# Low halves of R's mix on VectorE, with new places for split roots, one-hot rows, input transposes and tail squares

**Profile.** One profiled execution on the slowest core, in us unless ns is written; L12 is line 12 of the kernel. 1 busy time (PEld: TensorE's weight loads), 2 busy tenths in 40 slices (PEclk: granted clock), 3 DMA queues, 4 the chain that ended last, 5 costly groups with the idle time before them and its releaser, 6 DMA issues.

```text
span 3048.5 us, 40818 instructions
## 1 busy us (share of the span) xinstructions
PE 2695.5 (88%) x12356; PEld 2115.8 (69%) x12356; DVE 2206.0 (72%) x3617; ACT 1814.0 (60%) x3735; POOL 1726.5 (57%) x1004
## 2 busy tenths in 40 slices
PE   5699989999998999888999898999888999889984
PEld 4577777777776777777777776777776777777763
DVE  6667777667777668787667786677776677776764
ACT  5456665566655666555666655666655665556545
POOL 4445665564665555755555655556655556655543
PEclk9899999999999999999999999999999999999986
DMA  7333333333333333433333333333333333333310
GB/s 260 111 125 125 138 132 118 118 131 125 138 124 118 117 126 136 138 104 125 121 134 138 129 106 125 124 125 138 138 111 124 125 124 138 124 124 113 122 70 28
DMA packets 93642, 380.11 MB, mean 125 GB/s; under 512 B 7058, under 2 KB 7698, under 8 KB 60948
## 3 DMA queue, kind: packets, MB, share of 16 engines
q1 hardware_dynamic: 93460, 378.41, 35.4%
HBM read 336.44 MB, written 41.94 MB: 124 GB/s over the span
## 4 chain that ended last, share of the span: by engine, by line
PE 33%; DVE 29%; issue 17%; POOL 10%; ACT 9%; DVEq 1%; ACTq 0%; DMA 0%; POOLq 0%; SPq 0%
DVE acc L1235 7%; PE proj_ps L959 6%; PE proj_ps L960 6%; PE proj_ps L961 6%; PE head_ps L1133 4%; DVE raw_mix L1223 3%; POOL x L491 3%; ACT junk L597 3%; ACT xf L676 2%; DVE va L1229 2%; DVE tg L1260 2%; POOL mix_lo L477 2%; PE turn_ps L1137 2%; DVE xf L1384 2%; PE head_ps L973 2%
## 5 line engine op out<-in xcount | busy, mean ns | idle before, releaser
L959 PE MATMUL proj_ps<-mix_hi,w_slot 128*128 128x512 f32 x2048 | 900.9, 440 | 10.3 <-POOL mix_lo L477 10.3
L960 PE MATMUL proj_ps<-mix_lo,w_slot 128*128 128x512 f32 x2048 | 850.0, 415 | 0.0
L961 PE MATMUL proj_ps<-mix_hi,w_slot 128*128 128x512 f32 x2048 | 844.8, 413 | 0.0
L477 POOL TENSOR_TENSOR mix_lo<-raw_mix,mix_hi 128x1024 fp32r<-128x1024 f32 x256 | 640.5, 2513 | 338.9 <-ACT mix_hi L622 338.9
L498 POOL TENSOR_TENSOR head_rs<-head_ve,mhalf 128x64 f32<-128x64 f32 x32 | 337.6, 10549 | 614.9 <-DVE head_ve L1264 614.9
L959 PEld LDWEIGHTS proj_ps<-mix_hi,w_slot 128*128 128x128 f32 x2048 | 416.4, 203 | 116.3 <-issue 25.8
L960 PEld LDWEIGHTS proj_ps<-mix_lo,w_slot 128*128 128x128 f32 x2048 | 412.8, 202 | 103.0 <-issue 15.1
L961 PEld LDWEIGHTS proj_ps<-mix_hi,w_slot 128*128 128x128 f32 x2048 | 410.4, 200 | 102.7
L1223 DVE SCALAR_TENSOR_TENSOR raw_mix<-dx,vec,xnT 128x512 f32<-128x512 f32 x512 | 448.0, 910 | 37.1 <-POOL mix_lo L477 33.2
L622 ACT ACTIVATE mix_hi<-raw_mix 128x1024 fp32r<-128x1024 f32 x256 | 264.3, 1062 | 224.4 <-DVE raw_mix L1223 217.5
L1235 DVE TENSOR_TENSOR_SCAN acc<-decay,carry,va 128x512 f32<-128x512 f32 x128 | 255.2, 1994 | 9.1
(11 more groups left out here) (183 smaller groups left out, 5453.0 us busy)
## 6 DMA issues: line engine op xcount, KB each, us to landing
w_slot<-w_stream SPq DMA_DIRECT2D x250, 1024.0 KB, 5.0
xa<-x SPq DMA_DIRECT2D x32, 1024.0 KB, 7.9
x<-x SPq DMA_DIRECT2D x32, 1024.0 KB, 5.3
out<-x SPq DMA_DIRECT2D x32, 1024.0 KB, 4.3
w_stream<-w_slot SPq DMA_DIRECT2D x2, 2048.0 KB, 9.6
w_plain<-w_proj SPq DMA_DIRECT2D x3, 1024.0 KB, 7.2
w_stream<-o_hi SPq DMA_DIRECT2D x2, 1024.0 KB, 4.9
w_stream<-o_lo SPq DMA_DIRECT2D x2, 1024.0 KB, 4.9
```

The lines of the kernel that those rows point to most:

```text
L477: pool.tensor_tensor(mix_lo[q % 2][:, cs, :], raw_mix[p][:], mix_hi[q % 2][:, cs, :].bitcast(F32), ALU.subtract).then_inc(lo_done[q], 1)
L959: pe.matmul(proj_ps[m][:], weight[:, m, 0, cols], hi, start=(c == 0), stop=False)
L960: pe.matmul(proj_ps[m][:], weight[:, m, 0, cols], lo, start=False, stop=False)
L961: last = pe.matmul(proj_ps[m][:], weight[:, m, 1, cols], hi, start=False, stop=(c == C - 1))
```

**Starting point.**

- median of three runs: 3049.36 us (3049.08 to 3050.34)
- the profiled execution: its own time, and the span in the trace: 3050.32 us, 3048.5 us
- busy: TensorE, VectorE, ScalarE, GpSimd: 88%, 72%, 60%, 57%
- chain that ended last, by engine: TensorE 33%, VectorE 29%, issue 17%, GpSimd 10%, ScalarE 9%
- mean granted clock of TensorE: 0.935
- granted clock at 1480 to 1490, 1490 to 1500, 1500 to 1510, 1510 to 1520, 1520 to 1530 us: 1.00, 0.82, 0.84, 0.85, 0.98
- VectorE busy in the five stretches of 10 us from 1500 to 1550 us: 3.64, 9.77, 9.89, 10.00, 9.86 us
- in the step read: one-hot, split-root and first input transposes on TensorE start at: 1498.56, 1517.06, 1533.37 us
- one projection matmul follows the next after, at full clock / behind a wait: 0.23 / 0.43 us
- the product and addition into `va` with u (L1238) at 1515.82 us: 0.75 us

**Reference program.**

```python
xn = layernorm(x); shifted = roll(xn, 1, axis=1)
mix = lambda m, W, b: (m*xn + (1-m)*shifted) @ W.T + b
g, r, k, v = mix(mg, Wg, bg), mix(mr, Wr, br), mix(mk, Wk, bk), mix(mv, Wv, bv)
acc = scan(lambda a, kv: decay*a + kv, k*v)      # decay = exp(-exp(w)), along the tokens
rw = r * (acc + u*k*v)
x = x + layernorm((sigmoid(g) * norm_in_each_of_16_heads(rw)) @ Wo.T + bo)
xf = layernorm(x)
cluster = argmax(curve(xf @ cluster_sigs.T)); tile = argmax(curve(xf @ sigs.T)[cluster])
comp = tanh(gelu(xf @ w1 + b1) @ w2 + b2)
hh = relu(comp @ spline_w1[tile] + spline_b1[tile])
mag = hh @ spline_w2[tile] + spline_b2[tile]
y = xf + mag * directions[tile] * scale
x = x + layernorm(layernorm(y) * gamma + beta)
```

**Change tried.** GpSimd no longer writes the low halves of R's mix; VectorE does, by a new function of the same form, behind `magnitude`; GpSimd's first root of `e` goes behind the low halves of the first two head chunks. On VectorE `head_halves` and the first two chunks of GATE's mix stand ahead of `key_value(0)`, `directed(e, 0)` goes behind `key_value(2)`, `key_value(3)` behind GATE's last mix chunks, and two `gate_centered` go to later links of the curve. On TensorE the one-hot transposes go behind `project(V, 3)` and their tables behind `project(K, 0)`; the split roots' transposes go from behind `project(K, 2)` to behind `project(K, 1)`, with the first two directions behind them; the spread stands between `project(K, 2)` and `project(K, 3)`; the input's transposes come one projection chunk later. ScalarE takes the squares of `e`'s first two groups later, and in the tail squares the output rows 2 and 3 ahead of V's second high half, row 2 also ahead of `squares_first(h, 0)`. No arithmetic is changed.

```diff
@@ -497,18 +497,15 @@
...
                                        ALU.pow).then_inc(head_rs_done, 1)
-                if do_proj:
-                    low_part(s, R, 0)
-                    low_part(s, R, 1)
                 if do_mix:
                     root_input(a)
-                if do_end:
-                    root("d", e, 0)
                 if do_proj:
...
                     low_heads(h, 1)
+                if do_end:
+                    root("d", e, 0)
                 if do_proj:
@@ -772,22 +769,22 @@
...
                     act.activation(rsT[0:2 * H, :], head_ps[1][0:2 * H, :], ACT.Copy).then_inc(rsT_done, 1)
+                if do_mix:
+                    norm_input(a, 0)
+                    norm_input(a, 1)
+                if do_proj:
+                    high_part(s, GATE, 0)
+                if do_norm:
+                    high_heads(h, 0)
+                    high_heads(h, 1)
+                if do_mix:
+                    norm_input(a, 2)
+                    norm_input(a, 3)
                 if do_end:
...
                     close_squares("d", e, 0)
-                if do_mix:
-                    norm_input(a, 0)
-                    norm_input(a, 1)
-                if do_proj:
-                    high_part(s, GATE, 0)
-                if do_norm:
-                    high_heads(h, 0)
-                    high_heads(h, 1)
-                if do_mix:
-                    norm_input(a, 2)
-                    norm_input(a, 3)
                 if do_proj:
@@ -823,13 +820,13 @@
...
                 if do_norm:
+                    squares_out(h, 2)
                     squares_first(h, 0)
-                if do_mix:
-                    high_part(a, V, 1)
-                if do_norm:
-                    squares_out(h, 2)
                     squares_out(h, 3)
                     close_squares("b", h, 1)
+                if do_mix:
+                    high_part(a, V, 1)
+                if do_norm:
                     normalise_first(h, 0, e if do_end else None)
@@ -1038,6 +1035,8 @@
...
                     last.then_inc(var_done, 1)
+                if do_proj:
+                    project(s, V, 3)
                 if do_end:
@@ -1047,7 +1046,7 @@
...
                 if do_proj:
-                    project(s, V, 3)
+                    project(s, K, 0)
                 if do_end:
@@ -1057,13 +1056,7 @@
...
                 if do_proj:
-                    project(s, K, 0)
                     project(s, K, 1)
-                if do_end:
-                    directions_group(e, 0)
-                    directions_group(e, 1)
-                if do_proj:
-                    project(s, K, 2)
                 if do_norm:
@@ -1071,12 +1064,16 @@
...
                     last.then_inc(rs_turned, 1)
-                if do_proj:
-                    project(s, K, 3)
+                if do_end:
+                    directions_group(e, 0)
+                    directions_group(e, 1)
+                if do_proj:
+                    project(s, K, 2)
                 if do_norm:
...
                 if do_proj:
+                    project(s, K, 3)
                     project(s, R, 0)
@@ -1088,14 +1085,13 @@
...
                     project(s, R, 2)
+                    project(s, R, 3)
                 if do_mix:
...
                 if do_proj:
-                    project(s, R, 3)
+                    project(s, GATE, 0)
                 if do_mix:
                     turn_groups(s, a, e if do_end else None, (2, 3))
-                if do_proj:
-                    project(s, GATE, 0)
                 if do_norm:
@@ -1222,6 +1218,13 @@
...
                                          xnT[:, c, 0:T], ALU.mult, ALU.add).then_inc(raw_done[q], 1)
+
+            def low_part(s, q, p):
+
+                dve.wait_ge(hi_done[q], 2 * s.n + p + 1)
+                cs = slice(2 * p, 2 * p + 2)
+                dve.tensor_tensor(mix_lo[q % 2][:, cs, :], raw_mix[p][:], mix_hi[q % 2][:, cs, :].bitcast(F32),
+                                  ALU.subtract).then_inc(lo_done[q], 1)
 
@@ -1406,8 +1409,8 @@
...
                         mix_chunk(s, R, {4: 1, 7: 2, 10: 3}[k])
-                    if do_norm and k in (2, 6):
-                        gate_centered(h, {2: 2, 6: 3}[k])
+                    if do_norm and k in (5, 8):
+                        gate_centered(h, {5: 2, 8: 3}[k])
                     if do_end:
@@ -1417,25 +1420,28 @@
...
                 if do_proj:
+                    low_part(s, R, 0)
+                    low_part(s, R, 1)
+                if do_norm:
+                    head_halves(h)
+                if s.least == 0:
+                    low_weights(GATE)
+                if do_proj:
+                    mix_chunk(s, GATE, 0)
+                    mix_chunk(s, GATE, 1)
                     key_value(s, 0)
...
                 if do_norm:
-                    head_halves(h)
-                if do_end:
-                    directed(e, 0)
-                if s.least == 0:
-                    low_weights(GATE)
-                if do_proj:
-                    key_value(s, 2)
-                    mix_chunk(s, GATE, 0)
-                    mix_chunk(s, GATE, 1)
-                if do_norm:
                     normalise(h, 0)
...
                 if do_proj:
-                    key_value(s, 3)
+                    key_value(s, 2)
+                if do_end:
+                    directed(e, 0)
+                if do_proj:
                     mix_chunk(s, GATE, 2)
                     mix_chunk(s, GATE, 3)
+                    key_value(s, 3)
                 if do_norm:
```

More of the change, by code:

```diff
@@ L790, in body @@
                     norm_input(a, 3)
+                if do_end:
+                    for g in range(2):
+                        act.wait_ge(y_done, G * e.n + g + 1)
+                        square_row("d", e, g, xf[:, g, :])
+                    close_squares("d", e, 0)
                 if do_proj:
@@ L825, in body @@
                 if do_norm:
+                    squares_out(h, 2)
                     squares_first(h, 0)
+                    squares_out(h, 3)
+                    close_squares("b", h, 1)
                 if do_mix:
@@ L829, in body @@
                 if do_norm:
-                    squares_out(h, 2)
-                    squares_out(h, 3)
-                    close_squares("b", h, 1)
                     normalise_first(h, 0, e if do_end else None)
@@ L1419, in body @@
                 if do_proj:
-                    key_value(s, 0)
-                    key_value(s, 1)
+                    low_part(s, R, 0)
+                    low_part(s, R, 1)
                 if do_norm:
                     head_halves(h)
-                if do_end:
-                    directed(e, 0)
                 if s.least == 0:
@@ L1428, in body @@
                 if do_proj:
-                    key_value(s, 2)
                     mix_chunk(s, GATE, 0)
                     mix_chunk(s, GATE, 1)
+                    key_value(s, 0)
+                    key_value(s, 1)
                 if do_norm:
```

**Predicted.** TensorE's mid-step waits set the pace, VectorE is the next limit. Gains of 3.8 and up to 1.5 us, 5.3 together, were cut to about 3.2 us a step: times 31 about 99 us, so 2950 us, between 2895 and 3012.

**After the run.** Run time went up by 6.7%.

The changed kernel takes 3255.18 us (median of four runs, 3249.42 to 3255.69) against 3049.22 us: a ratio of 1.067, with an interval of 1.0653 to 1.069. It is slower by 206 us, 6.6 us for each of 31 steps. The profiled execution has a span of 3253.6 us and a mean granted clock of 0.891, where it was 0.935.

The account below looks back on a forecast made before the run.

Parts of the forecast that it names:

- The residual rows then find VectorE late: Tail on VectorE: key-value chain ends only about 2 us earlier, so the 5.3 us gain is cut to about 3.2.
- The slack of 0.74 us: Slack read for the residual rows on VectorE, taken as the reason they would find VectorE late.
- The fourth V chunk fills the one-hot wait, TensorE reaches the end of K's second chunk about 5 us earlier: TensorE, mid-step: V's fourth chunk fills the one-hot wait (66.3 us over 32 steps); K's second chunk ends near 1505 us.
- One wait of 4 to 5 us stays, since the power ends only at 1509.3 us: TensorE before the split roots' transposes: they are asked for earlier, so a 4 to 5 us wait stays, slow clock behind.
- The gain up to the transposes: TensorE: split roots' transposes start near 1510 instead of 1517 us, with 3.3 us more work behind them: 3.8 us won.
- The slow clock behind this wait: TensorE behind the wait for the split roots: the slow clock was forecast to stay.
- The later input transposes save up to 1.5 us more: TensorE's wait for the routed output (45.1 us over 32 steps): up to 1.5 us more saved, if VectorE keeps up.
- the two low halves cost VectorE: VectorE takes on both low halves from GpSimd: about 2.3 us, by the subtraction of the same size.
- less slow work was left on VectorE: VectorE loses work slowed beside GpSimd's 5.46 us; one row shows 2.71 us for work of 0.75; 3.3 us for all.
- The strongest way to the other side: VectorE, full from 1510 to 1550 us, gets more work and stays slowed: 1.5 us more a step, 3096 us; slower 0.08.

**Why the prediction was wrong.**

I forecast 2950 us, between 2895 and 3012, and the kernel took 3255.

**The main cause was left out of the sum.** The reordering on ScalarE's tail, which squares the output rows 2 and 3 ahead of V's second high half, was described but given no price. Put alone into the kernel before, it makes 3254.9 us of 3049.3, as much as the whole slowdown. GpSimd works in a fixed order and has V's second low half ahead of the root for those rows; the low half now starts later than the root's input is ready, so the root comes 3.35 us late in place of 0.85. TensorE then waits 2.7 us (3.3 us in the changed kernel) for the last normalised rows in place of 1.2, and its clock falls from 2.4 to 1.2 GHz for the 12 us of the scores and hidden products: 6.94 and 5.65 us in place of 3.69 and 3.65. With the wait filled by unused matmuls, the reordering costs 47 us in place of 205, and the changed kernel takes 3086.9 us in place of 3255.2. So some four fifths of the slowdown go with the clock, the rest with the later rows. The other moves make the tail late too: with ScalarE's old order put back, the changed kernel still took 3124.8 us, 75 more than the kernel before.

**"The residual rows then find VectorE late": the wrong engine, and the wrong kind of price.** The rows of the tail did come later, but not for VectorE. It stood idle for GpSimd's root longer than before (all rows, before and then after):

```profile
DVE x L1280 <- POOL rs_b L459: 142.7, 64, 6.4
```

```profile
DVE x L1283 <- POOL rs_b L459: 214.6, 64, 6.4
```

The slack of 0.74 us that I read belongs to the first pair of rows; ahead of the last pair, for which TensorE waits, VectorE was idle 3.21 us before the change and 4.66 after. I also took microseconds off the gain for the tail one for one. A wait of TensorE was worth more than its length here: the products behind it run at half pace. With the old tail order in the changed kernel the mean wait was 2.0 us against 1.2, and the clock fell in 18 of 32 steps; the time was 3124.8 us. The Trainium skill, in "TensorE: Matmul & The Clock Gate" (HAM oscillation — how this bites in real kernels), describes a kernel in which the idle gaps of TensorE make its clock fall again each time, so that the next compute starts slow. The traces agree with it on what follows a wait; but the waits of that kernel are longer than the 2.7 us here, so the page alone didn't say that this tail would fall.

**"The fourth V chunk fills the one-hot wait, TensorE reaches the end of K's second chunk about 5 us earlier": it was 0.8 to 1.6 us.** Counted from the start of the variance products, that end came after 16.1 us (1588.75 to 1604.87) in place of 16.9 (1584.89 to 1601.80) or, in the step that the forecast read, 17.7 (1492.35 to 1510.05). The wait did go, from 66.3 to 6.1 us in all. But I had counted on the half clock behind it to go as well. In the kernel before, the clock fell as that wait began (0.62 from 1588.5 to 1589.0, with the wait beginning at 1588.5). In the changed kernel it falls among the variance products, with TensorE never idle, and V's last chunk runs at half of it, as it did before: 5.1 us, where full clock needs 2.8. TensorE and then VectorE in the changed kernel:

```profile
1588.75 4.40 PE L1034 MATMUL head_ps<-cst,sq 128*128 128x16 f32 x32
...
1598.26 0.61 PE L1045 MATMUL turn_ps<-cst,onehot 128*128 128x128 f32 x4
```

```profile
1591.54 0.90 DVE L1359 TENSOR_TENSOR onehot<-hot 128x128 f32<-128x128 f32 x4
...
1602.54 0.29 DVE L1375 TENSOR_TENSOR hp<-tS,comp 128x128 f32<-128x128 f32 x1 [9.12 <-ACT tS L759]
...
1604.10 2.36 DVE L1226 TENSOR_TENSOR mix_lo<-raw_mix,mix_hi 128x1024 fp32r<-128x1024 f32 x2
1606.38 0.18 DVE L1273 CAST head_hl<-head_rs 128x64 fp32r<-128x64 f32 x1
```

The one-hot rows are ready at 1592.4 and turned only at 1598.3. VectorE, which needs the tables that come from them, stands idle 9.1 us in place of 7.2.

**"One wait of 4 to 5 us stays, since the power ends only at 1509.3 us": it was 2.0 us, and not for the power.** The power ended 2.3 us before VectorE split the roots, at 1604.0 against 1606.4; VectorE had the magnitude and the low halves in front. The gain up to the transposes, 3.8 us by the forecast, was 4.0 us in the mean in the kernel that has the change with ScalarE's old tail order and unused matmuls in the tail's wait (the kernel with the filled tail, below). That the sum came out there is in part luck, since the 5 us and the 4 to 5 us of wait in it were both too large. The slow clock behind this wait, which I kept, was gone in the changed kernel: the 4 us around the end of a wait of 2.0 us show a clock of 1.00, where around the end of one of 3.6 us they had shown 0.64. In the kernel with the filled tail it came back in 19 of 24 steps.

**"The later input transposes save up to 1.5 us more": they lost.** Their wait went from 45.1 to 58.5 us in all, since VectorE delivers the routed output later, and the second pair of directions now waits too (32.2 us). In the kernel with the filled tail their wait was 2.60 us in most steps against 1.59, and behind it the clock fell, in 18 of 24 steps, where it never had before. This and the longer tail took back 3.6 us a step of the 4.0 that the first part had won: that kernel measured 3046.6 us, a ratio of 0.9989 (0.9979 to 0.9999), and not the 2950 us that the sum gave.

**What was right:** the two low halves cost VectorE 2.36 us a step (forecast 2.3), and less slow work was left on VectorE by more than that. The clean number is that of the kernel with the filled tail: VectorE is busy 52 us less than before though it got 75 us of work more, some 4 us a step; I had put 3.3. (The 92 us of the changed kernel hold the tail order's part, which alone lowered VectorE's busy time by 45 us with the halves still on GpSimd.) How much of it comes from the halves and how much from VectorE's new order wasn't tried. It helped little, since VectorE's place in the order, not its load, held TensorE up. The strongest way to the other side that I named, VectorE too full, at 3096 us, was not the one that came.

What stays open: how much of the loss behind the split roots comes from the later directions and how much from the later roots of the routed end; neither was tried alone. Nor was the wait before the input transposes filled, to see what its fall of the clock costs. The filled kernels also start the last transposes at a slightly other time than unfilled ones would.

**What to carry to other kernels.**

Read every line of a reordering against the fixed order of each engine behind it: moving V's high half a few places back on ScalarE delayed a small root that GpSimd has queued behind the low half, which needs that high half. Price a wait of the matmul engine by the clock of the work that follows as well as by its length, and look how much work lies there: here it was 7.3 us at full clock. Where a stretch at half clock follows a wait, check when the clock fell: if it did before the wait or as it began, work put into the wait may win only the wait.

**What the runs showed of the hardware that I had not expected.**

The clock fell behind waits of 2.7 us in the tail (2.66 us, then 0.50 for the next 12 us). With ScalarE's old order in the changed kernel it fell behind 16 of 19 tail waits of 2.1 to 2.2 us, and behind one of the ten of 1.7 to 1.8 us. But the length of the wait alone doesn't settle it. Behind the 2.0 us ahead of the split roots the clock never fell in the 24 middle steps of the changed kernel:

```profile
1606.00:1610.00 4.00, 3.12 (x16) 1.00 0.70 248
```

In the kernel with the filled tail it fell behind that same wait, 2.0 to 2.35 us long, in 19 of 24. What makes the difference no run here shows.

It also fell with TensorE busy without a gap, among the variance products of 16 columns. From 1590 to 1591 us it was still 1.00 in the changed kernel, and then:

```profile
1591.00:1592.00 1.00, 1.00 (x9) 0.72 0.00 0
1592.00:1593.00 1.00, 1.00 (x7) 0.50 0.00 0
```

And unused matmuls in a wait, 2.6 us of them in each step, made the kernel with ScalarE's tail order alone faster by 158 us, though they add work and end no wait.
